# A two-layer graph attention kernel: per-edge normalising replaced by a node pass to a table, and lanes by sorted row tiles with segmented scans

**Trace summary.** One profiled execution on the slowest core, in us unless ns is written; L12 is line 12 of the kernel. 1 busy time (PEld: TensorE's weight loads), 2 busy tenths in 40 slices (PEclk: granted clock), 3 DMA queues, 4 the chain that ended last, 5 costly groups with the idle time before them and its releaser, 6 DMA issues.

```text
span 412.3 us, 6690 instructions; the slowest of 8 cores (378.7 to 412.3 us)
## 1 busy us (share of the span) xinstructions
PE 228.6 (55%) x1907; PEld 170.7 (41%) x1907; DVE 227.0 (55%) x582; ACT 209.2 (51%) x564; POOL 178.1 (43%) x148
## 2 busy tenths in 40 slices
PE   0000014311537585975968867678788799776600
PEld 0000013300227372944747546357565567544500
DVE  0389866400487586767656867468773524133420
ACT  1466921300256656685647886476864424446200
POOL 6403635775008384844644836656355402000010
PEclk9999999999976878789869989969989989669865
DMA  8999004899403627361575573764440601400000
GB/s 228 324 330 329 27 1 116 209 264 305 150 1 105 202 77 231 94 213 46 156 238 172 166 248 102 213 219 107 153 154 14 211 4 39 167 23 2 2 36 6
DMA packets 19002, 58.60 MB, mean 142 GB/s; under 512 B 1996, under 2 KB 1996, under 8 KB 18448
## 3 DMA queue, kind: packets, MB, share of 16 engines
q0 software_dynamic: 8864, 30.68, 23.6%
q1 hardware_dynamic: 10096, 27.44, 21.8%
HBM read 57.06 MB, written 1.31 MB: 142 GB/s over the span
## 4 chain that ended last, share of the span: by engine, by line
PE 33%; issue 19%; DVE 18%; ACT 15%; DMA 5%; another core or an unknown queue 4%; DVEq 1%; ACTq 0%; POOL 0%; SPq 0%; POOLq 0%
PE psum L1192 8%; PE psum L1270 7%; PE psum L1285 5%; DMA ring<-in_adj 4%; PE psum L1298 4%; PE psum L1345 2%; ACT p L1058 2%; ACT xa L1089 2%; ACT ring L1001 2%; DVE nm L747 2%; ACT kT L953 2%; DVE aggT L579 1%; PE psum L1373 1%; DVE hT L408 1%
## 5 line engine op out<-in xcount | busy, mean ns | idle before, releaser
L1192 PE MATMUL psum<-cst,ring 128*128 128x128 f32 x288 | 56.3, 340 | 44.2 <-issue 19.3
L493 POOL TENSOR_TENSOR x_sum<-x_sum,xa 128x1024 f32<-128x1024 f32 x16 | 37.7, 2354 | 81.4 <-ACT xa L1089 81.4
L1192 PEld LDWEIGHTS psum<-cst,ring 128*128 128x128 f32 x288 | 40.5, 174 | 58.4 <-issue 57.9
L484 POOL DMA_INDIRECT ring<-in_kv,idx x36 | 34.3, 953 | 45.3 <-PE psum L1325 31.8
L1270 PE MATMUL psum<-a,ring 128*128 128x128 f32 x288 | 40.9, 304 | 16.0 <-DVE a L715 9.3
L1270 PEld LDWEIGHTS psum<-a,ring 128*128 128x128 f32 x288 | 38.3, 215 | 18.9 <-issue 18.7
L475 POOL DMA_INDIRECT ring<-in_x,idx x36 | 34.9, 968 | 12.6 <-issue 8.1
L497 POOL TENSOR_TENSOR v_sum<-v_sum,va 128x1024 f32<-128x1024 f32 x16 | 37.8, 2360 | 0.0
L1285 PE MATMUL psum<-hT,wrep 128*128 128x512 f32 x72 | 34.2, 619 | 0.0
L408 DVE COPY hT<-psum 128x512 f32<-128x512 f32 x18 | 12.4, 690 | 33.6 <-issue 15.5
L953 ACT ACTIVATE kT<-psum 128x512 f32<-128x512 f32 x36 | 20.7, 595 | 17.2 <-PE psum L1192 12.1
(11 more groups left out here) (186 smaller groups left out, 507.3 us busy)
## 6 DMA issues: line engine op xcount, KB each, us to landing
ring<-in_adj SPq DMA_DIRECT2D x4, 2048.0 KB, 16.7
xa<-in_x SPq DMA_DIRECT2D x16, 512.0 KB, 3.8
va<-in_kv SPq DMA_DIRECT2D x16, 512.0 KB, 4.2
w_sb<-in_w SPq DMA_DIRECT2D x1, 1024.0 KB, 17.7
cst<-in_consts SPq DMA_DIRECT2D x1, 681.0 KB, 4.7
ring<-in_x,idx POOLq DMA_INDIRECT x36
ring<-in_kv,idx POOLq DMA_INDIRECT x36
v_sum<-in_a SPq DMA_DIRECT2D x1, 512.0 KB, 18.6
```

What stands on the lines that cost most here:

```text
L484: pool.indirect_dma_start(kvr[:, q % RING, g].rearrange("p k d -> p (k d)"), None, kv, bass.IndirectOffsetOnAxis(at, 0)).then_inc(kv_in[q ...
L493: pool.tensor_tensor(x_sum[:], x_sum[:], xa[:, c % 2], ALU.add).then_inc(x_added, 1)
L1192: last = pe.transpose(bank[:, c * P:(c + 1) * P], of(c), ident)
```

**Timings so far.**

- time, median of 3 runs: 416.2 us
- profiled execution, its span on the slowest core: 412.3 us (cores 378.7 to 412.3)
- busy on that core: PE 228.6, PE weight load 170.7, DVE 227.0, ACT 209.2, POOL 178.1 us
- DMA: 58.60 MB, mean 142 GB/s; 1996 of its packets under 512 B
- HBM: read 57.06 MB, written 1.31 MB
- chain that ended last: PE 33%, issue 19%, DVE 18%, ACT 15%, DMA 5%

**Task.**

```python
# x (4096, 512) f32; adj (4096, 4096) int32, 0.195% ones: about 8 neighbours a row
def layer0(h, adj, W, a):                       # 8 heads of 64
    hp = einsum('nd,hdf->hnf', h, W)
    f_src, f_dst = hp . a[:, :64], hp . a[:, 64:]
    e = leaky_relu(f_src[:, :, None] + f_dst[:, None, :], 0.2)
    att = softmax(where(adj > 0, e, -9e15), axis=-1)
    return elu(einsum('hij,hjf->hif', att, hp))
def layer1(q, x2, v, adj):                      # scaled dot product, 8 heads
    s = where(adj > 0, q @ x2.T / 8, -9e15)     # per head
    return softmax(s) @ v
x = x + layer0(relu(layernorm(x)), adj, W, a)
x = x + layer1(relu(layernorm(x)), x2, v, adj)
```

**Patch.** A node pass goes over all 4096 nodes first, in 8 chunks of 4 tiles: it normalises x, stores h to a table in HBM (528 floats a node), transposes it, and stores 16 scores a node beside it. The rows keep their four tiles of 128; each tile is sorted and placed alone, in 9 groups of 14 or 15 rows. Lanes gather from the table, so that they neither normalise nor transpose x. Scores of a whole tile lie as 72 lines (9 groups x 8 heads) by 128 lanes, and the softmax over a row's edges is a pair of segmented scans forward and backward. The sum of h for the means is made on TensorE, as that of v, which loads in 8 chunks after the first lanes; `w`, the third and fourth adjacency tile and the keys are loaded behind the first tile's lanes too. Layer 1 is one to two tiles behind layer 0. Fields of the constants and the handing over of them change with it.

```diff
+GS = 9
+NB = [14] * 7 + [15, 15]
+CH = 4
+KR = 14
-                def add_chunk(c):
-                    pool.wait_ge(all_h, c + 1)
...
-                    pool.tensor_tensor(x_sum[:], x_sum[:], xa[:, c % 2], ALU.add).then_inc(x_added, 1)
...
+                for q in range(NCHUNK):
+                    sp.wait_ge(x_h, CH * (q + 1))
+                    sp.dma_start(htab_t[:, q * CH:(q + 1) * CH, 0:D], xa[:, q % XA]).then_inc(h_out[q], 16)
+                    if q >= 2:
+                        store_scores(q - 2)
+                    if 1 <= q and q - 1 + XA < NCHUNK:
+                        load_x(q - 1 + XA)
+                    if q == 4:
+                        load_adj(1)
...
+                sp.wait_ge(prep0, 1)
+                sp.dma_start(w_sb[:], w.rearrange("(c p) n -> p c n", p=P)).then_inc(w_in, 16)
+                load_adj(2)
+                load_adj(3)
...
+                def gather_h(s, g):
+                    if s:
+                        pool.wait_ge(agg_done, (s - 1) * GS + g + 1)
+                    pool.indirect_dma_start(xl[:, g, :], None, htab, bass.IndirectOffsetOnAxis(idx[:, s, g:g + 1], 0)
+                                            ).then_inc(h_in[g], 16)
...
+                pool.wait_ge(idx_done, 1)
+                for q in range(NCHUNK):
+                    pool.wait_ge(h_out[q], 16)
+                pool.wait_ge(score_out, 16 * NCHUNK)
+                gather_own(0)
+                for g in range(GS):
+                    gather_h(0, g)
+                gather_rows(1)
+                pool.wait_ge(idx_done, 2)
+                pool.wait_ge(x_used, NCHUNK)
...
+                for p in range(RT - 1):
+                    s = p + 1
...
+                    gather_own(s)
+                    for g in range(GS):
+                        gather_h(s, g)
+                    for n in ((range(KR), (), range(KR, KR + GS))[p]):
+                        gather_kv(n // GS, n % GS)
...
+                def segment_max(e, s, scores):
+                    link(dve.tensor_tensor_scan(e[:, 1, :], cut[:, s, 0, :], scores, -BIG, ALU.add, ALU.max))
+                    link(dve.tensor_tensor_scan(e[:, 2, ::-1], cut[:, s, 1, ::-1], e[:, 1, ::-1], -BIG, ALU.add, ALU.max))
+                def segment_share(e, s, layer):
+                    dve.wait_ge(exp_done[layer], s + 1)
+                    link(dve.tensor_tensor_scan(e[:, 2, :], keep[:, s, 0, :], e[:, 1, :], 0.0, ALU.mult, ALU.add))
+                    link(dve.tensor_tensor_scan(e[:, 0, ::-1], keep[:, s, 1, ::-1], e[:, 2, ::-1], 0.0, ALU.mult, ALU.max))
+                    link(dve.reciprocal(e[:, 2, :], e[:, 0, :]))
+                    dve.tensor_tensor(e[:, 0, :], e[:, 1, :], e[:, 2, :], ALU.mult).then_inc(att_done[layer], 1)
...
+                node_statistics(0)
+                node_offset(0)
+                scan_mask(0)
+                node_statistics(1)
+                shortlist(0)
...
+                keep_scores(7)
+                scan_mask(1)
+                shortlist(1)
+                describe(1)
+                place(1)
+                unpack(1)
+                assign(1)
+                columns(1)
+                mark_cuts(1)
+                prepare0(0)
+                shift0(0)
+                segment_share(e0, 0, 0)
+                weights(0, 0)
...
+                for p in range(RT):
+                    s1, s2, sort = p - 1, p - 2, p + 2
...
+                    if sorts and not p:
+                        row_offset(p)
+                        scan_mask(sort)
+                        shortlist(sort)
...
+                    if more:
+                        prepare0(p + 1)
+                    if sorts:
+                        columns(sort)
+                    if more:
+                        shift0(p + 1)
+                    if has1:
+                        mask_scores(s1, 0)
...
+                def node_strips(q):
...
+                    for c in range(ND):
+                        last = pe.matmul(bank[c * 32:(c + 1) * 32, :], wa[:, c, :], hT[:, q % 2, c, :], start=True,
+                                         stop=True, tile_position=(0, c * 32))
+                    last.then_inc(strips, 1)
...
+                def sum0(s, g):
...
+                    pe.wait_ge(h_in[g], 16 * (s + 1))
...
+                    for c in range(ND):
+                        w_ = H * NB[g]
+                        last = pe.matmul(agg[n % 2][:, c * P:c * P + w_], xl[:, g, c * P:(c + 1) * P], a0[:, g, :, 0:NB[g]],
+                                         start=True, stop=True)
+                    last.then_inc(agg_done, 1)
```

More of the change, by code:

```diff
@@ L86, in starts @@
[L86 to L100, removed]
-        at += n
-    return at
-NCONST = _fields()
+REC = 2 * S + 2
+EDGE = S + 1
@@ new lines, with piece_of, _table @@
+SPREAD = 64
+GS = 9
+NB = [14] * 7 + [15, 15]
+P0 = [sum(NB[:g]) for g in range(GS)]
+B = 16
+GH = GS * H
+TRIO = 3
+NTRIO = GS // TRIO
+PIECES = ((0, 3), (3, 7), (7, 9))
+HROW = D + 2 * H
+CH = 4
+NCHUNK = NT // CH
+XA = 4
+KR = 14
+XA_SLOT, WT_SLOT = 6, 4
+IN_XL = 32
+AHEAD = 3
+VALUES_AT = ((1, 8), (2, -1), (2, 2), (2, 8), (3, -1), (3, 2), (3, 8), (4, 3))
+def piece_of(g):
+    return [n for n, (lo, hi) in enumerate(PIECES) if lo <= g < hi][0]
+def _table(fields):
+    at, table = 0, {}
+    for name, n in fields:
+        table[name] = (at, n)
+        at += n
+    return table, at
@@ L111, in load_exp_and_ln, with build @@
                                                  engine=act.engine))
[L114 to L145, removed]
+def build(nc, x, kv, xo, adj, w, wt, acol, consts, bconsts, base, htab, out):
     with ExitStack() as ctx:
@@ L201, in sparse @@
[L201 to L208, removed]
@@ new lines, in sparse @@
+        ablk = sb("ablk", [P, ND, 2 * H])
+        base_sb = sb("base_sb", [P, 1])
+        share32 = sb("share32", [P, 32])
+        stx = sb("stx", [P, 2, CH, 6])
+        mvx = sb("mvx", [P, NT, 2])
+        lnx = sb("lnx", [P, CH])
+        rstdx = sb("rstdx", [P, NT])
+        nbx = sb("nbx", [P, NT])
+        ones8 = sb("ones8", [P, TOP], BF16)
+        nth = sb("nth", [P, NS * TOP], U32)
+        key = sb("key", [P, NS * TOP])
+        rest = sb("rest", [P, NS * TOP])
+        found = sb("found", [P, RT, S + 1])
@@ L393, in read @@
-        def read(instruction, step):
-            return instruction.then_inc(tr_read[ORDER[step] % 2], 1)
-        def wait_read(engine, step):
-            engine.wait_ge(tr_read[ORDER[step] % 2], ORDER[step] // 2 + 1)
-        def keep_hT(engine, copy, q, groups):
-            if q:
-                engine.wait_ge(sc0_done, q)
-            for g in groups:
-                n = q * QG + g
-                engine.wait_ge(tr_done["h"], n + 1)
-                read(copy(hT[:, :, g * P:(g + 1) * P], tr[ORDER["h", n] % 2].rearrange("p (c n) -> p c n", c=ND)),
-                     ("h", n))
@@ new lines, in _ @@
+                shortlist(0)
+                node_offset(1)
+                node_statistics(2)
+                describe(0)
+                node_offset(2)
+                place(0)
+                keep_scores(0)
+                node_statistics(3)
+                node_offset(3)
+                unpack(0)
+                keep_scores(1)
+                assign(0)
+                node_statistics(4)
+                node_offset(4)
+                columns(0)
+                keep_scores(2)
+                node_statistics(5)
@@ new lines, in _ @@
+                take_shift1(RT - 2)
+                segment_share(e1, RT - 2, 1)
+                mask_scores(RT - 1, 0)
+                weights(1, RT - 2)
+                dve.wait_ge(done["mv"], 1)
+                tr.read(dve.tensor_copy(mean_v, tr.bank(("mv", 0))), ("mv", 0))
+                tr.wait_read(dve, ("mv", 0))
+                for s in range(RT - 2):
+                    add_mean(s).then_inc(y_done, 1)
+                mask_scores(RT - 1, 1)
+                keep_sums(RT - 2, 0)
@@ new lines, in _ @@
+                mask_scores(RT - 1, 2)
+                keep_sums(RT - 2, 1)
+                add_mean(RT - 2)
+                link(add_mean(RT - 1))
+                take_shift1(RT - 1)
+                keep_sums(RT - 2, 2)
+                segment_share(e1, RT - 1, 1)
+                add_outputs(RT - 2)
+                tr.wait_read(dve, ("o1", RT - 2))
+                dve.sem_inc(y_done, 1)
+                weights(1, RT - 1)
+                for j in range(NTRIO):
+                    keep_sums(RT - 1, j)
@@ L1062, in keep_o1T @@
[L1062 to L1071 removed]
+                act.wait_ge(sets, 7)
@@ new lines, in keep_q, with keep_kT @@
+                def keep_q(s):
+                    act.wait_ge(done["q"], s + 1)
+                    if s:
+                        act.wait_ge(sc_done, s * GS)
+                    bank = tr.bank(("q", s)).rearrange("p (c n) -> p c n", c=ND)
+                    for k in range(2):
+                        half = slice(k * F, (k + 1) * F)
```

(96 more changed lines are left out.)

1991 lines of the change are left out of this document (912 added, 1079 removed).

**Effect.** New time over old: 0.928, so faster.

The changed kernel takes 385.5 us (median of 5 runs, 384.0 to 395.0) against 416.1 us; the ratio is 0.928, with a 95% interval from 0.918 to 0.938. It is faster by 7%, as forecast in direction, but 325 us was forecast and the range ended at 362.

A forecast was written before the change was run, and what follows sets the result against it. The prediction saw chained work, not one full engine, before; after, a DMA-bound node pass, then four VectorE-paced passes. 82 + 40 + 48 + 48 + 35 + 65 + 7 = 325 us, 8 times in 10 between 295 and 362.

The forecast's parts named there:

- node pass, up to the second tile's mask: Head of the kernel: 25 MB moved by the DMA at 306 GB/s, about 82 us, before the h gathers can start.
- sort of the second tile, first scores and scans: After the node pass: VectorE scans, sorts and places the second tile, 30 us, then first scores and scans, 10 us.
- first pass: Main stage, a pass that still sorts a tile: paced by VectorE, 48 us.
- second pass: Main stage, the other pass that still sorts a tile: paced by VectorE, 48 us.
- third pass: Main stage, a pass without a tile to sort: paced by VectorE, 35 us.
- fourth pass and the last tile: End of the main stage: 35 us for a pass without sorting, 30 us for the last tile's keys, scores and sums.
- last store and end: End of the kernel: 7 us for the last stores and for issue.
- The step that failed first: Node pass at the head: its length taken from bytes alone, 25 MB at 306 GB/s, about 82 us.
- The second step: Passes that still sort: 16 us scan and sort, 8 segmented scans and weights, 6 products read, rest waits; 48 us each.
- The third: Main stage: all four passes paced by VectorE, 48 us for each of two and 35 for each of two.
- The fourth: Main stage on the slower cores: four passes and the last tile estimated at 196 us where 300 stood.
- The strongest case against it: Node pass: table writes halve the DMA rate, gathers held until 170 us, passes take 60 us each; 425 us, no chance given.

**Why the prediction had the direction and missed the size.**

**What made it faster.** The change took work out of the main stage, which here runs from the first weighted sum (the first matmul that adds up gathered rows by their weights) to the issue of the last store: the lanes no longer normalise, transpose and score x, and the means no longer need 75 us of additions on GpSimd and a second normalising on ScalarE and VectorE. On core 3, the slowest in the traces of both kernels, the stage fell from 270.2 to 235.1 us, while the first weighted sum came 9.0 us later. In that stage TensorE's busy time fell from 206.8 to 158.7 us, VectorE's from 159.7 to 94.2, ScalarE's from 161.0 to 80.6 and GpSimd's from 123.3 to 66.5. The kernel before, with most of that work cut in its lanes and in its chunks for the means and its order of steps untouched, had a stage of 246.8 us on that core and took 378.1 us against 415.2 (11 us of that ahead of the first weighted sum). So the work taken out gives 23 of the 35 us and is the main cause of the gain on the slowest core, which is the gain that was measured. On core 5, of the die with the shorter times, it gives less than half: the change shortened the stage by 53.7 us, from 262.0 to 208.3, and the cuts by 16.5, to 245.5. What gave the rest, 12 us on core 3 and 37 on core 5, no run isolated; the new order of steps, in four passes of a tile each, is the candidate. With the cut in the lanes alone the kernel took 399.7 us, and the stage was 264.3 us on core 3 and 263.1 on core 5, at a lower granted clock (0.74 and 0.75, for 0.87 and 0.90 before). The prediction named the lanes, whose work alone gave the stage little here, and left the chunks out.

**The forecast in terms, beside two cores.** The sum was 82 + 40 + 48 + 48 + 35 + 65 + 7 = 325 us. The last 65 were 35 for a pass and 30 for the last tile. Times of the changed kernel in us; a pass runs from the first weighted sum of one tile to that of the next. Core 5 is of the die with the shorter times.

| term | forecast | core 3 | core 5 |
|---|---|---|---|
| node pass, up to the second tile's mask | 82 | 102.9 | |
| sort of the second tile, first scores and scans | 40 | 32.4 | |
| both: first weighted sum | 122 | 135.3 | 133.9 |
| first pass | 48 | 63.5 | 55.1 |
| second pass | 48 | 46.6 | 43.2 |
| third pass | 35 | 45.9 | 38.0 |
| fourth pass and the last tile | 65 | 79.1 | 72.0 |
| last store and end | 7 | 16.1 | 15.8 |
| whole | 325 | 386.5 | 358.0 |

**The step that failed first: the node pass priced by bytes alone.** It was put at 25 MB over 306 GB/s, 82 us. It took 102.9 us at 230 GB/s, in its middle (40 to 80 us) as in the mean: the bytes were right, 23.7 MB, and the rate was not. VectorE took a chunk's statistics only after waiting for TensorE's products of earlier chunks, and ScalarE waited 27 us for them. With the statistics one chunk earlier the first weighted sum came 10.9 us earlier (7 to 14 by core) and the kernel took 378.1 us; from 40 to 80 us the DMA engines of core 2 were then full, at 283 GB/s, and TensorE still waited 9 us for sorting steps of the first tile. So about half of this term's miss was the order of the statistics; the rest no run isolated.

**The second step: a pass added up from pieces of VectorE's work.** A pass that still sorts a tile was put at 48 us: 30 of VectorE's work, 16 of it scan and sort, and 18 for all waits. But in the first pass VectorE waits from 135.3 to 164.2 us, busy for 0.55, while TensorE sums and projects, and only then mask, scan and shortlist of the third tile follow in series. Moving them into VectorE's idle time gave a first pass of 49.8 us instead of 63.5 and a kernel of 373.3 us instead of 385.5. This is the largest piece that a run isolated of the miss of 61 us (386.5 for 325).

**The third: all four passes taken as paced by VectorE.** In the third pass VectorE is busy 17.1 of 45.9 us on core 3 and TensorE 36.8; on core 5 it is 17.2 and 33.2 of 38.0. TensorE comes nearest to setting its length, and the forecast had no term for TensorE's work. With the sums of v on TensorE cut to a sixteenth the kernel took 382.2 us, 3 less, near the noise; on the four cores of the die with the shorter times TensorE's busy time in the stage fell by 4.9 to 8.7 us and the stage by 1.9 to 5.6. So not all of its work is in the chain. The fourth pass and the last tile, put at 65 us, took 79.1 on core 3 and 72.0 on core 5; why is open.

**The fourth: the slower cores.** The stage was estimated at 196 us. Core 5 did it in 208.3, core 3 in 235.1, with the same busy time of VectorE (94.4 and 94.2 us) and of ScalarE (80.7 and 80.6); TensorE's was 149.4 and 158.7. TensorE's projections show the difference. Its lists for the first tile, core 3 and then core 5 (start, us; in brackets the idle time ahead):

```profile
149.59 3.23 PE L490 MATMUL psum<-aggT,w_sb 128*64 128x128 f32 x48 [1.13 <-ACT aggT L1216]
153.84 0.27 PE L490 MATMUL psum<-aggT,w_sb 128*64 128x128 f32 x1 [1.03 <-issue]
154.58 0.45 PE L490 MATMUL psum<-aggT,w_sb 128*64 128x128 f32 x3 [0.46 <-issue]
156.78 1.56 PE L490 MATMUL psum<-aggT,w_sb 128*64 128x128 f32 x12 [1.76 <-issue]
158.27 5.84 PE L401 MATMUL psum<-w_sb,sm 128*128 128x512 f32 x8
```

```profile
147.00 3.71 PE L490 MATMUL psum<-aggT,w_sb 128*64 128x128 f32 x64 [1.13 <-ACT aggT L1216]
150.65 3.70 PE L401 MATMUL psum<-w_sb,sm 128*128 128x512 f32 x8
```

The same 64 matmuls take 3.7 us on core 5 and 8.7 us on core 3, with gaps for which no wait is recorded; on core 0, of the same die as core 3, they take 5.4 us. Over all four tiles TensorE and its weight loads stand idle 19.9 us in this way before the projections on core 3 and 4.0 us on core 5. The kernel before has the distance too, but earlier: its first weighted sum starts at 101.3 us on core 5 and at 126.3 on core 3, whose chain of waits ahead of it holds these two (start and length in us, what):

```profile
78.27 15.39 issue
94.42 12.08 another core or an unknown queue
```

All four cores of that die have two such pieces there, 20 to 27 us together, and none of the other die has one of over 5 us. That is why the change cost the slowest core only 9 us at the head where it cost core 5 33 us, and why the stage shrank less on core 3 (35 us) than on core 5 (262.0 to 208.3, 54 us). The forecast read the old kernel on core 3 alone. It also took the first score products of the lanes, near 110 us, for the first weighted sum: it put its own 122 us about 10 us later than now, and 122 is 4 us earlier than the 126.3 of core 3. The 300 us that it set against its 196 run from there to the end of the span; from the first weighted sum to the last store they were 270. With the sums of v cut and 8 MB of its loads left out the kernel took 379.1 us and the dies stayed 19.8 us apart, so those loads aren't the reason. What holds these cores stays open. The Trainium skill, Runtime: NRT & Kernel Launch, section "Instruction fetch mechanics", says that an engine fetches its instructions in blocks of 16 KiB through a DMA queue of its own while it executes, and that this is mostly hidden. The changed kernel's profile agrees on the blocks for one of its two instruction queues (21 packets, 0.34 MB, about 16 KB each); on the other, 19 packets carry 0.16 MB, about 8 KB each. That late blocks make these gaps, no run here shows.

**What was not the reason.** The granted clock fell to 0.55 and 0.50 in the waits for the second tile's sort. With matmuls added there and in the next such wait it was 0.80 and 1.00, the mean of core 3 went from 0.812 to 0.865, and the kernel took 386.4 us.

**What held.** The durations of single instructions held, and so did the direction. The strongest case against it, that writing the table of 8.4 MB slows the DMA to half its rate, didn't come about: 230 GB/s is three quarters of 306. The second pass came out near its number (46.6 us for 48), but by luck: TensorE is busy 35.9 us of it and VectorE 24.2, and the forecast had VectorE pace it. The sort and the first scores were 8 us shorter than estimated. The last term was 9 us too small: between the issue of the last store and the end of the span lie 16.1 us after and 15.8 before, which could have been read ahead.

**What to carry to other kernels.**

Work that leaves a stage of linked short steps is paid back only in part: here 48 us of TensorE's and 65 to 80 us of VectorE's and ScalarE's busy time gave 35 us on core 3 and 54 on core 5. A forecast of such a rewrite should lay the steps of one pass on a line, with what each engine does meanwhile, since a scan that follows a residual in the same queue costs its full length (12 us here) though its engine is idle a moment before. And read the trace of a core of each die before pricing a head or a stage: a difference between cores with the same instructions is no work that a change can remove.

**What the runs showed of the hardware.**

- Two dies with the same program differed by 20 to 28 us in the trace of every kernel here (378.9 and 357.8 us in the changed one, where core 3 and core 5 have the same busy time of VectorE and of ScalarE in the stage and a granted clock within 0.03 in each pass). The difference sat mostly ahead of the first weighted sum in one kernel and in the main stage of the other. Over all runs it went from 7 to 45 us.
- Keeping TensorE busy raised the granted clock from 0.55 and 0.50 to 0.80 and 1.00 in the filled waits. The third pass was then granted 0.87 instead of 0.93 on core 3, 0.96 instead of 0.89 on core 0 and 0.95 instead of 0.96 on core 5.
- Cutting the lanes' work in the old kernel lowered TensorE's busy time in the stage from 206.8 to 193.2 us and came with a granted clock of 0.74 instead of 0.87 (core 3).
- Loads of 8 KB a partition beside stores of 2 KB rows into HBM ran together at 283 GB/s on core 2 in the reordered node pass (40 to 80 us); the kernel before, with loads alone, showed 306 GB/s in its first 40 us.
